# The last experts' tiles: the bias product goes from TensorE to an addition on VectorE, and expert numbers are loaded four at a time

## The chip, the cores and the metric

The kernel runs on one core of one Trainium2 chip. The metric is the device time of one execution in microseconds, as the median of the runs shown. A profile is one execution taken by the hardware profiler, with a time of its own.

## The reference, cut to what matters

Two layers of attention, each followed by a mixture of experts, on 16 x 256 tokens of width 128. The change concerns only the last mixture of experts: each token goes to the one expert with the best gate, and the result, scaled by the gate's share, is added to the token's row.

```python
def _L1_ffn_ref(hidden_states, w_red, wg, w1, b1, w2, b2):
    E, D, F, GATE_DIM = (8, 128, 512, 16)
    ...
    gates = jax.nn.softmax(logits, axis=1)
    idx = jnp.argmax(gates, axis=1)
    scores = jnp.take_along_axis(gates, idx[:, None], axis=1)
    h = jax.nn.gelu(jnp.einsum('td,edf->etf', x, w1) + b1[:, None, :], approximate=False)
    y = jnp.einsum('etf,efd->etd', h, w2) + b2[:, None, :]
    out = jnp.take_along_axis(y, idx[None, :, None], axis=0)[0]
    out = out * scores
x = x + _L1_ffn_ref(_layernorm(x, axis=-1), ...)
```

For a token row x with share s and expert e the output row is x + s (h w2[e] + b2[e]).

## The kernel before, in words

The kernel is written with one hand-ordered program per engine (SP, POOL, VectorE, ScalarE, TensorE) and semaphores between them. Its stages follow each other: first attention, first mixture of experts, second attention with the routing of the last mixture running beside it, and at the end the tiles of the last experts.

While the second attention runs, every token is given a place in a table in HBM that is sorted by expert (POOL, L855). A token's row there has 132 columns: its 128 values, its share (column D), its number, and shift and scale of its layer norm. VectorE then works out a list of 39 tiles of 128 sorted rows (`tile_list`, L1325), in two parts: the first eight tiles after most tokens are counted (slot 278 of the attention's loop), the other 31 at its end. The list holds for each tile the expert's number, in the SBUF tensor `tile_expert`, and the tile's first row, in `tile_row`.

The last stage is software-pipelined over the 39 tiles, with a function `tile_step(j, p)` on each of three engines (VectorE L1365, ScalarE L1629, TensorE L2044), `sorted_rows` on SP (L630) and `store` on POOL (L888). The helper `pipelined` (L149) unrolls the first and last steps in Python and puts the middle into a loop of 4 or 8 steps; for VectorE tiles 3 to 7 are unrolled, tiles 8 to 31 are the loop, in three rounds of eight, and from tile 32 on the steps are unrolled again. Tiles 0 and 1 are begun at given slots of the attention's loop (`READY_AT`, `TURN_AT`, `GELU_AT`, L74), tile 2 right after it. For tile j:

- SP loads the register with the tile's first row (L633) and fetches the rows into `xr[p]`, one of eight buffers (L634).
- VectorE makes `hj`, the normalised rows (L1370). It then loads the tile's expert number from `tile_expert` into a register of its queue with `value_load` (L1376), and copies that expert's weights and biases, 1156 columns, from the table `w_all` that holds all eight experts into one of four buffers `w_own` (L1377), addressed by the register. `w_own` has w1 (512 columns), w2 (512), b1 (4) and b2 (128, broadcast over the partitions).
- TensorE transposes `hj` (L2051), and ScalarE copies the transpose to `hjT` (L1634).
- TensorE, one step later, makes the four up products (L2061), and ScalarE the four Gelus with the bias b1 (L1641).
- TensorE, two steps later, makes the bias product (L2072): a constant matrix `from_first`, ones in row 0 and zeros elsewhere, times the columns b2 of `w_own`. It opens the sum in the PSUM bank, and after the wait for Gelu the four down products (L2075) are added to it. Each f32 product is two instructions.
- VectorE, three steps later, makes `rj` = share times the sum in PSUM plus the row (L1383).
- POOL scatters `rj` to the output rows by token number (L891), and SP waits for that scatter before it reuses `xr[p]` eight tiles later.

So step j of TensorE is the transpose of tile j, the up products of tile j-1 and the down products of tile j-2; step j of VectorE is hj and the copy of tile j and rj of tile j-3. rj waits for TensorE (L1380) and for the store of the tile two before, since `rj` has two buffers (L1382). `from_first` is filled by POOL in the first microseconds (L683 and L685).

The order in VectorE's step before the change, with the queue's load between hj and the copy:

```python
nc.vector.tensor_scalar(hj[:, p % 2], ...).then_inc(hj_done, 1)
if alive(j - 4, TILES):
    dve.wait_ge(down5_mm, j - 3)
...
e = dve.value_load(tile_expert[0:1, bass.ds(j, 1)], min_val=0, max_val=E1 - 1)
nc.vector.tensor_copy(w_own[:, p % 4], w_all[:, bass.ds(e, 1), :]...).then_inc(own_done, 1)
```

Of the kernel before, what the change touches and what calls it, by code (L numbers as in the profile page):

```python
# [13 lines left out]
ALU = mybir.AluOpType  # L14
# [3 lines left out]
P = 128  # L18
BATCH, SEQ, D = 16, 256, 128
# [36 lines left out]
E1, I1, GD = 8, 512, 16  # L56
TILES = NT + E1 - 1
# [5 lines left out]
STATS_PARTS = NT // PART_TILES  # L63
ID_ROW = D + 2
NO_TOKEN = 1 << 20
W_ALL = 2 * I1 + I1 // P + D


EXP_LAG = 25
# [74 lines left out]
def alive(b, n):  # L144

    return not isinstance(b, int) or 0 <= b < n
# [14 lines left out]
def build(nc, t):  # L161
    ctx = ExitStack()
    with ctx:
        _build(nc, t, ctx)


def _build(nc, t, ctx):
    def sb(name, shape, dt=F32):
        return ctx.enter_context(nc.sbuf_tensor(name, shape, dt))

    def sem(name):
        return ctx.enter_context(nc.semaphore(name))

    bank = [ctx.enter_context(nc.psum_tensor(f"bank{n}", [P, 512], F32)) for n in range(8)]
# [29 lines left out]
    alibi = sb("alibi", [P, NH, SEQ + P])  # L204
# [18 lines left out]
    tile_expert = sb("tile_expert", [P, TILES], I32)  # L223
# [1 line left out]
    before_b = sb("before_b", [P, E1], BF16)  # L225
    from_right = sb("from_right", [P, QUAD, E1])
    quad_sum = sb("quad_sum", [P, 3, E1])
    from_first = sb("from_first", [P, P])
    back_row = sb("back_row", [P, E0, CT, 1], U32)
    is_first = sb("is_first", [P, E0, CT])  # L230

# [8 lines left out]
    def carve(shape, dt=F32):  # L240
        n = int(np.prod(shape[1:])) * (2 if dt == BF16 else 4) // 4
        a = arena[:, used[0]:used[0] + n]
        used[0] += n
        assert used[0] <= ARENA, used
        if dt != F32:
            a = a.bitcast(dt)
        if len(shape) > 2:
            names = "abcde"[:len(shape) - 1]
            a = a.rearrange(f"p ({' '.join(names)}) -> p {' '.join(names)}",
                            **{n: m for n, m in zip(names[1:], shape[2:])})  # L250
        return a
# [8 lines left out]
    h = carve([P, 2, QT, D])  # L260
# [78 lines left out]

    used[0] = 0  # L340
    w_all = carve([P, E1, W_ALL])
    w_own = alibi[:].rearrange("p h t -> p (h t)")[:, 0:4 * W_ALL].rearrange("p (a w) -> p a w", a=4)
    xr = carve([P, XR, ROW])
    hj = carve([P, 2, D])
    hjT = carve([P, 2, P])
# [6 lines left out]
    const_zero = sem("const_zero")  # L352
# [109 lines left out]
    tables_in = sem("tables_in")  # L462
# [17 lines left out]
    own_done = sem("own_done")  # L480
# [3 lines left out]
    gelu_done = sem("gelu_done")  # L484
    down5_mm = sem("down5_mm")
    rj_done = sem("rj_done")
    stored = [sem(f"stored{k}") for k in range(2)]


# [24 lines left out]
    def _(sp):  # L514
# [110 lines left out]
        for n, (name, width) in enumerate((("w1", I1), ("w2", I1), ("b1", I1 // P))):  # L625
            at = (0, I1, 2 * I1)[n]
            sp.dma_start(w_all[:, :, at:at + width], t[name]).then_inc(tables_in, 16)
        sp.dma_start(w_all[:, :, 2 * I1 + I1 // P:W_ALL], t["b2"].partition_broadcast(P)).then_inc(tables_in, 16)

# [17 lines left out]
    def _(pool):  # L647
# [32 lines left out]

        nc.gpsimd.memset(empty_row[:], 0.0).then_inc(empty_set, 1)
        pool.wait_ge(empty_set, 1)
        nc.gpsimd.memset(from_first[:], 0.0).then_inc(const_zero, 1)  # L683
        pool.wait_ge(const_zero, 5)
        nc.gpsimd.memset(from_first[0:1], 1.0)  # L685
        nc.gpsimd.memset(empty_row[:, D:D + 1], float(NO_TOKEN))
        nc.gpsimd.memset(empty_row[:, D + 1:D + 2].bitcast(U32), NO_TOKEN).then_inc(empty_set, 1)
        nc.gpsimd.memset(half[:], 0.5)
# [219 lines left out]
    def _(dve):  # L908
# [416 lines left out]
        def tile_list(counted, scratch, lo, hi):  # L1325
# [36 lines left out]
            nc.vector.tensor_scalar(tile_row[:, lo:hi], owner[:, lo:hi], float(P), float(E1 * T - P), ALU.mult, ALU.min).then_inc(slots5_done, 1)  # L1362
            dve.wait_ge(slots5_done, QUADS + 2 if lo else LISTED)

        def tile_step(j, p):  # L1365
            if alive(j, TILES):
                dve.wait_ge(xr_in[p], 16 // XR * (j - p) + 16)
                if alive(j - 2, TILES):
                    dve.wait_ge(trj, j - 1)
                nc.vector.tensor_scalar(hj[:, p % 2], xr[:, p, 0:D], xr[:, p, D + 3:D + 4], xr[:, p, D + 2:D + 3],  # L1370
                                        ALU.mult, ALU.add).then_inc(hj_done, 1)
                if alive(j - 4, TILES):
                    dve.wait_ge(down5_mm, j - 3)
                if isinstance(j, int) and j == 0:
                    dve.wait_ge(tables_in, 80)
                e = dve.value_load(tile_expert[0:1, bass.ds(j, 1)], min_val=0, max_val=E1 - 1)  # L1376
                nc.vector.tensor_copy(w_own[:, p % 4], w_all[:, bass.ds(e, 1), :].rearrange("p a w -> p (a w)")).then_inc(own_done, 1)  # L1377
            c, q2, r = j - 3, (p + 1) % 2, (p - 3) % XR
            if alive(c, TILES):
                dve.wait_ge(down5_mm, c + 1)  # L1380
                if alive(c - 2, TILES):
                    dve.wait_ge(stored[q2], 8 * (c - q2))  # L1382
                nc.vector.scalar_tensor_tensor(out=rj[:, q2], in0=bank[4 + q2][:, 0:D], scalar=xr[:, r, D:D + 1],  # L1383
                                               in1=xr[:, r, 0:D], op0=ALU.mult, op1=ALU.add).then_inc(rj_done, 1)

# [2 lines left out]
        for slot3 in range(FIRST_SLOT, LAST_SLOT):  # L1388
# [47 lines left out]
            if slot3 in READY_AT:  # L1436
                tile_step(READY_AT.index(slot3), READY_AT.index(slot3))
# [3 lines left out]
            for g in range(NG - NGM):  # L1441
                if slot3 == LATER_ADD[g]:
                    later_add(g)

        tile_step(2, 2)
        tile_list(bank[7][:, 0:E1], oh.rearrange("p a t e -> p (a t e)"), XR, TILES)
        pipelined(dve, tile_step, TILES, 3, XR, XR, XR - 1, begin=3)

    @block.scalar
# [239 lines left out]
    def _(pe):  # L1689
# [354 lines left out]
        def tile_step(j, p):  # L2044
            if alive(j, TILES):
                pe.wait_ge(hj_done, j + 1)
                if isinstance(j, int) and j == 0:
                    pe.wait_ge(max3_done, NH * BATCH)
                if alive(j - 2, TILES):
                    pe.wait_ge(hjT_done, j - 1)  # L2050
                nc.tensor.transpose(bank[p % 2][:, 0:P], hj[:, p % 2], ident[:]).then_inc(trj, 1)  # L2051
            c, q, q2 = j - 1, (p - 1) % 4, (p - 1) % 2
            if alive(c, TILES):
                pe.wait_ge(hjT_done, c + 1)
                pe.wait_ge(own_done, c + 1)
                if isinstance(c, int) and c == 0:
                    pe.wait_ge(exp3_done, NH * BATCH)
                if alive(c - 2, TILES):
                    pe.wait_ge(gelu_done, c - 1)
                for f in range(I1 // P):  # L2060
                    last = nc.tensor.matmul(bank[2 + q2][:, P * f:P * f + P], w_own[:, q, P * f:P * f + P], hjT[:, q2],  # L2061
                                            start=True, stop=True)
                last.then_inc(up_mm, 1)
            c, q, q2 = j - 2, (p - 2) % 4, p % 2
            if alive(c, TILES):
                if alive(c - 2, TILES):
                    pe.wait_ge(rj_done, c - 1)
                elif c == 0:
                    pe.wait_ge(po_copied, NH // HG * BATCH)
                else:  # L2070
                    pe.wait_ge(res3_done, BATCH)
                nc.tensor.matmul(bank[4 + q2][:, 0:D], from_first[:], w_own[:, q, 2 * I1 + I1 // P:W_ALL], start=True, stop=False)  # L2072
                pe.wait_ge(gelu_done, c + 1)
                for f in range(I1 // P):
                    last = nc.tensor.matmul(bank[4 + q2][:, 0:D], gj[:, q2, f, :], w_own[:, q, I1 + D * f:I1 + D * f + D],  # L2075
                                            start=False, stop=(f == I1 // P - 1))
                last.then_inc(down5_mm, 1)

        for slot3 in range(FIRST_SLOT, LAST_SLOT):
# [44 lines left out]
            if slot3 in TURN_AT:  # L2124
                tile_step(TURN_AT.index(slot3), TURN_AT.index(slot3))
# [3 lines left out]
        nc.tensor.matmul(bank[7][:, 0:E1], ones_b[:], before_b[:], start=True, stop=True).then_inc(count5_mm, 1)  # L2129

        pipelined(pe, tile_step, TILES, 2, 4, 4, 3, begin=2)


# [44 lines left out]
```

## Time and profile before

| | |
|---|---|
| median of 3 runs | 827.2 us (824.84 to 828.62) |
| profiled execution, its own time | 830.42 us |
| its span, first to last instruction | 828.7 us |
| TensorE products, busy | 759.7 us (92%) |
| VectorE busy | 496.5 us (60%) |
| ScalarE busy | 413.8 us (50%) |
| POOL busy | 444.3 us (54%) |
| mean granted TensorE clock | 0.955 of full speed |

How to read it: times in the views are microseconds from the span's start. PE is TensorE's products, PEld its loads of stationary operands, which run ahead of the products and show the pace of issue; the ends of products are modelled, so a busy PE is not PE at its peak. DVE is VectorE, ACT ScalarE. A letter q behind an engine's name (DVEq) is its queue: loads of registers, register arithmetic, waits, which do not count as busy. An entry such as `[0.51 <-PE bank L2075]` gives the engine's idle time before the instruction and what ended it; "issue" is time in which it waited for nothing that the profile shows. PEclk is the granted clock of TensorE in a stretch, 1.00 for 2.4 GHz and 0.50 for 1.2 GHz.

### The profile page before, as it was taken

Reading aid. Unit: us, or ns where it says so; the run is one execution under the profiler, and the core shown is the slowest. Engines: PE = TensorE matmul, PEld = TensorE weight load, DVE = VectorE, ACT = ScalarE, POOL = GpSimd, SP = SyncE. Lnnn points to the kernel's source line nnn. Section 1 sums busy time; section 2 is a strip of 40 time slices with the busy share of each in tenths; the row PEclk is TensorE's granted clock in tenths of the full one; section 3 lists DMA queues with packets and bytes.
Section 4 is the critical chain, followed back from the end, with each engine's and each line's share of the span. In section 5 each row is a group of like instructions: output and inputs, shape, how many; then the busy total and the mean of one; then the engine's idle time right before and its main releaser. Section 6 shows DMA issues by size and latency. Waiting matters only on the chain.

```text
span 828.7 us, 17912 instructions
## 1 busy us (share of the span) xinstructions
PE 759.7 (92%) x5345; PEld 534.0 (64%) x5345; DVE 496.5 (60%) x1825; ACT 413.8 (50%) x1023; POOL 444.3 (54%) x741
## 2 busy tenths in 40 slices
PE   4898989999999999988889999999999899689994
PEld 3787936666578687735555566666566454389994
DVE  4898364442222323242877888988898674466661
ACT  3575232222232323133256777877777677446662
POOL 5411405777572342435355576878678455455663
PEclk9899599999999999999988999999999999779998
DMA  9999999311102423123755544455554404312220
GB/s 247 204 237 187 189 187 176 117 52 52 46 18 73 125 83 113 37 67 82 144 103 101 104 105 105 111 118 106 117 109 94 80 16 166 108 40 62 55 58 14
DMA packets 102941, 87.13 MB, mean 105 GB/s; under 512 B 8157, under 2 KB 93360, under 8 KB 100700
## 3 DMA queue, kind: packets, MB, share of 16 engines
q1 hardware_dynamic: 96444, 74.62, 44.6%
q0 software_dynamic: 5600, 11.16, 4.4%
q8 instruction: 36, 0.59, 0.3%
q10 hardware_dynamic: 816, 0.39, 0.2%
q14 instruction: 45, 0.37, 0.2%
HBM read 43.67 MB, written 42.05 MB: 103 GB/s over the span
## 4 chain that ended last, share of the span: by engine, by line
PE 64%; POOL 11%; DVE 11%; issue 5%; DMA 4%; ACT 3%; POOLq 0%; SPq 0%; ACTq 0%; DVEq 0%
PE bank L1792 9%; PE bank L1793 8%; PE bank L1815 5%; PE bank L1976 5%; PE bank L1844 4%; PE bank L2061 4%; PE bank L2075 4%; POOL arena L843 4%; PE bank L1927 4%; PE bank L1955 4%; DMA arena<-arena 3%; PE bank L1868 2%; PE bank L1766 2%; DVE rt L1222 1%; POOL sorted_rows L855 1%
## 5 line engine op out<-in xcount | busy, mean ns | idle before, releaser
L1532 ACT ACTIVATE arena<-bank 128x512 f32<-128x512 f32 x256 | 151.4, 596 | 46.4 <-PE bank L1955 20.3
L1126 DVE TENSOR_TENSOR arena<-arena,bank 128x320 f32<-128x320 f32 (+1 forms) x112 | 64.1, 573 | 158.5 <-ACT arena L1502 158.4
L1502 ACT ACTIVATE arena<-bank 128x320 f32<-128x320 f32 (+1 forms) x112 | 56.5, 506 | 170.0 <-PE bank L1793 170.0
L1222 DVE CUSTOM_DVE_ANT_0 rt<-bank,alibi 128x256 f32<-128x256 f32 x288 | 109.4, 420 | 20.3 <-PE bank L1927 17.4
L1955 PE MATMUL bank<-arena 81*128 81x256 bf16 x512 | 105.2, 278 | 9.5 <-DMA arena<-arena 6.6
L1927 PE MATMUL bank<-arena 72*128 72x256 bf16 (+1 forms) x512 | 101.0, 279 | 4.9 <-DVE arena L1222 3.4
L1792 PE MATMUL bank<-arena 128*128 128x320 f32 (+1 forms) x224 | 98.4, 521 | 2.4 <-DVE arena L1126 2.4
L843 POOL TENSOR_TENSOR arena<-arena 128x234 f32<-128x234 f32 (+2 forms) x192 | 83.8, 469 | 25.5 <-ACT arena L1532 25.4
L1793 PE MATMUL bank<-arena 128*128 128x320 f32 (+1 forms) x224 | 94.4, 503 | 0.0
L1217 DVE TENSOR_REDUCE arena<-bank 128x2 f32<-128x512 f32 x112 | 76.4, 688 | 22.6 <-PE bank L1927 21.9
L719 POOL DMA_INDIRECT xg_rows<-arena,slot x64 | 61.8, 966 | 52.2 <-DVE slot L1084 33.0
L1976 PE MATMUL bank<-arena 128*32 128x256 f32 x1024 | 84.5, 405 | 0.0
L1927 PEld LDWEIGHTS bank<-arena 72*128 72x128 bf16 (+1 forms) x512 | 39.4, 100 | 64.0 <-issue 28.3
L782 POOL DMA_INDIRECT back_rows<-arena,back_row x40 | 39.7, 991 | 68.1 <-DVE arena L1154 58.3
L891 POOL DMA_INDIRECT out_x<-arena x39 | 48.3, 1239 | 36.1 <-DVE arena L1383 23.3
L1955 PEld LDWEIGHTS bank<-arena 81*128 81x128 bf16 x512 | 48.5, 100 | 25.0 <-DMA arena<-arena 8.3
L1793 PEld LDWEIGHTS bank<-arena 128*128 128x128 f32 x224 | 42.9, 192 | 33.6 <-issue 23.5
L1792 PEld LDWEIGHTS bank<-arena 128*128 128x128 f32 x224 | 36.5, 190 | 41.5 <-DVE arena L1126 32.5
L1641 ACT ACTIVATE arena<-bank,alibi 128x128 f32<-128x128 f32 x156 | 44.5, 368 | 25.0 <-PE bank L2061 25.0
L1815 PEld LDWEIGHTS bank<-arena 128*128 128x128 f32 x384 | 43.7, 192 | 4.6 <-issue 2.4
L1815 PE MATMUL bank<-arena 128*128 128x128 f32 x384 | 44.0, 276 | 1.4 <-DVE arena L1126 1.4
L2061 PE MATMUL bank<-arena,alibi 128*128 128x128 f32 x312 | 43.6, 286 | 0.0
(292 smaller groups left out, 1456.9 us busy)
## 6 DMA issues: line engine op xcount, KB each, us to landing
sorted_rows<-empty_row SPq DMA_DIRECT2D x1, 16896.0 KB
arena<-qk_parts SPq DMA_DIRECT2D x60, 192.0 KB
qk_parts<-arena SPq DMA_DIRECT2D x16, 384.0 KB, 2.8
back_rows<-empty_row SPq DMA_DIRECT2D x1, 4096.0 KB, 35.2
arena<-back_rows SPq DMA_DIRECT2D x16, 256.0 KB, 2.7
arena<-in_w SPq DMA_DIRECT2D x2, 2048.0 KB
arena<-qk_parts SPq DMA_DIRECT2D x30, 128.0 KB
xg_rows<-empty_row SPq DMA_DIRECT2D x1, 2600.0 KB, 24.3
```

The lines of the kernel that those rows point to most:

```text
L843: last = nc.gpsimd.tensor_tensor(pr, pr, factor[:, h - FULL, first - P * k:SEQ - P * k], ALU.mult)
L1126: nc.vector.tensor_tensor(out, sil[:, k, 0:out.shape[1]], bank[4 + k][:, 0:out.shape[1]], ALU.mult).then_inc(hid_done, 1)
L1217: nc.vector.tensor_reduce(nmax3[:, c % 2, :, h], bank[n % 2][:].rearrange("p (u k) -> p u k", u=QT), AX, ALU.max, negate=True).then_inc(ma ...
L1222: last = nc.vector.tensor_tensor_reduce(biased[n % 2 * QT + u], bank[n % 2][:, SEQ * u:SEQ * u + SEQ], alibi[:, h, P * (1 - u):P * (1 - u) ...
L1532: nc.scalar.activation(prT3[:, n % PR].rearrange("p k t -> p (k t)"), bank[2 + n % 2][:], ACT.Exp).then_inc(exp3_done, 1)
L1792: nc.tensor.matmul(bank[2 + k][:, 0:width], wg, rhs, start=True, stop=True)
L1793: nc.tensor.matmul(bank[4 + k][:, 0:width], wu, rhs, start=True, stop=True).then_inc(gu_mm, 1)
L1815: last = nc.tensor.matmul(bank[6 + q][:, D * j:D * j + D], hidden[:, q, f, P * j:P * j + P], w_sd[:, f, :], start=(f == 0), stop=(f == 7))
L1927: last = nc.tensor.matmul(bank[n % 2][:, SEQ * u:SEQ * u + SEQ], qs[0:rows, c % RING, h, P * u:P * u + P], ks[0:rows, c % RING, h, :], sta ...
L1955: last = nc.tensor.matmul(out, ks[0:KALL, c % RING, h, P * k:P * k + P], qs[0:KALL, c % RING, h, :], start=True, stop=not biases)
L1976: last = nc.tensor.matmul(bank[4][TILE * j:TILE * j + TILE, 0:SEQ], v3[:, c % VRING, u, HG * k + j, :], prT3[:, (HG * g + j) % PR, u, :], ...
L2061: last = nc.tensor.matmul(bank[2 + q2][:, P * f:P * f + P], w_own[:, q, P * f:P * f + P], hjT[:, q2], start=True, stop=True)
```

## The change

VectorE adds share times b2 to the rows in `xr[p]` itself, right after hj, reading b2 from the resident table `w_all` at an address from the expert's register. rj then takes the sum of the down products alone and the rows with the bias in them. The copy to `w_own` leaves b2 out (1028 columns), the bias product on TensorE is gone, and the first down product opens the sum. Every fourth step loads the expert numbers of four tiles ahead of everything else in it. A new semaphore `biased5` makes rj wait for the addition of its tile. The wait for the weights' tables of tile 0 stands ahead of the first load. `from_first` and its two fills are gone.

```diff
@@ -63,7 +63,8 @@
-W_ALL = 2 * I1 + I1 // P + D
+W_OWN = 2 * I1 + I1 // P
+W_ALL = W_OWN + D
@@ -339,7 +339,7 @@
-    w_own = alibi[:].rearrange("p h t -> p (h t)")[:, 0:4 * W_ALL].rearrange("p (a w) -> p a w", a=4)
+    w_own = alibi[:].rearrange("p h t -> p (h t)")[:, 0:4 * W_OWN].rearrange("p (a w) -> p a w", a=4)
@@ -680,9 +681,6 @@
-        nc.gpsimd.memset(from_first[:], 0.0).then_inc(const_zero, 1)
-        pool.wait_ge(const_zero, 5)
-        nc.gpsimd.memset(from_first[0:1], 1.0)
@@ -1362,24 +1360,33 @@
+        experts = {}
+
         def tile_step(j, p):
             if alive(j, TILES):
+                if isinstance(j, int) and j == 0:
+                    dve.wait_ge(tables_in, 80)
+                if p % 4 == 0:
+                    for k in range(4):
+                        if alive(j + k, TILES):
+                            experts[k] = dve.value_load(tile_expert[0:1, bass.ds(j + k, 1)], min_val=0, max_val=E1 - 1)
+                e = experts[p % 4]
                 dve.wait_ge(xr_in[p], 16 // XR * (j - p) + 16)
                 if alive(j - 2, TILES):
                     dve.wait_ge(trj, j - 1)
                 nc.vector.tensor_scalar(hj[:, p % 2], xr[:, p, 0:D], xr[:, p, D + 3:D + 4], xr[:, p, D + 2:D + 3],
                                         ALU.mult, ALU.add).then_inc(hj_done, 1)
+                nc.vector.scalar_tensor_tensor(out=xr[:, p, 0:D], in0=w_all[:, bass.ds(e, 1), 2 * I1 + I1 // P:W_ALL].rearrange("p a w -> p (a w)"),
+                                               scalar=xr[:, p, D:D + 1], in1=xr[:, p, 0:D], op0=ALU.mult, op1=ALU.add).then_inc(biased5, 1)
                 if alive(j - 4, TILES):
                     dve.wait_ge(down5_mm, j - 3)
-                if isinstance(j, int) and j == 0:
-                    dve.wait_ge(tables_in, 80)
-                e = dve.value_load(tile_expert[0:1, bass.ds(j, 1)], min_val=0, max_val=E1 - 1)
-                nc.vector.tensor_copy(w_own[:, p % 4], w_all[:, bass.ds(e, 1), :].rearrange("p a w -> p (a w)")).then_inc(own_done, 1)
+                nc.vector.tensor_copy(w_own[:, p % 4], w_all[:, bass.ds(e, 1), 0:W_OWN].rearrange("p a w -> p (a w)")).then_inc(own_done, 1)
             c, q2, r = j - 3, (p + 1) % 2, (p - 3) % XR
             if alive(c, TILES):
                 dve.wait_ge(down5_mm, c + 1)
                 if alive(c - 2, TILES):
                     dve.wait_ge(stored[q2], 8 * (c - q2))
+                dve.wait_ge(biased5, c + 1)
                 nc.vector.scalar_tensor_tensor(out=rj[:, q2], ...)
@@ -2069,11 +2076,10 @@
-                nc.tensor.matmul(bank[4 + q2][:, 0:D], from_first[:], w_own[:, q, 2 * I1 + I1 // P:W_ALL], start=True, stop=False)
                 pe.wait_ge(gelu_done, c + 1)
                 for f in range(I1 // P):
                     last = nc.tensor.matmul(bank[4 + q2][:, 0:D], gj[:, q2, f, :], w_own[:, q, I1 + D * f:I1 + D * f + D],
-                                            start=False, stop=(f == I1 // P - 1))
+                                            start=(f == 0), stop=(f == I1 // P - 1))
```

## Rows read from the trace of the kernel before

**Rows 1.** The chain of waits in the last stage: start, length, what; first and last pair.

```profile
741.40 0.89 PE bank L2061 x8
742.51 0.89 PE bank L2075 x8
...
811.33 0.89 PE bank L2061 x8
812.45 0.89 PE bank L2075 x8
```

**Rows 2.** Timeline of one step: start, length, engine, line, operation, operands [idle before].

```profile
766.45 0.14 PEld L2051 LDWEIGHTS bank<-ident,arena 128*128 128x128 f32 x1
...
766.85 0.35 DVE L1383 SCALAR_TENSOR_TENSOR arena<-bank,arena 128x128 f32<-128x128 f32 x1 [0.39 <-PE bank L2075]
...
767.12 0.34 DVE L1370 TENSOR_SCALAR arena<-arena 128x128 f32<-128x128 f32 x1
767.45 0.30 PEld L2072 LDWEIGHTS bank<-alibi,from_first 128*128 128x128 f32 x2
...
767.67 0.97 PEld L2075 LDWEIGHTS bank<-alibi,arena 128*128 128x128 f32 x8
767.76 1.14 ACT L1641 ACTIVATE arena<-bank,alibi 128x128 f32<-128x128 f32 x4 [0.62 <-PE bank L2061]
...
767.81 0.76 DVE L1377 COPY alibi<-arena 128x1156 f32 x1 [0.35 <-issue]
768.08 1.35 POOL L891 DMA_INDIRECT out_x<-arena  x1 [0.75 <-issue]
768.56 0.14 PEld L2051 LDWEIGHTS bank<-ident,arena 128*128 128x128 f32 x1
...
768.90 0.35 DVE L1383 SCALAR_TENSOR_TENSOR arena<-bank,arena 128x128 f32<-128x128 f32 x1 [0.33 <-PE bank L2075]
```

**Rows 3.** VectorE's queue at lines 1376 and 1377: count, duration min/median/max in ns, first and last start.

```profile
L1376 DVEq FUSED_REGOPS  x63: 53/190/210, 720.9 to 809.6; - x63
L1376 DVEq TENSOR_LOAD <-tile_expert x39: 300/305/556, 720.3 to 809.3; - x39
L1376 DVEq SEQ_ASSERT  x39: 23/23/35, 721.1 to 809.8; - x39
...
L1377 DVEq FUSED_REGOPS  x39: 57/57/71, 721.2 to 809.9; - x39
```

**Rows 4.** Timeline of VectorE in the second attention: two additions of the same kind.

```profile
440.00 0.61 DVE L1189 SCALAR_TENSOR_TENSOR xw<-arena,gate_w,xw 128x128 f32<-128x128 f32 x2
```

**Rows 5.** Timeline where the tiles start.

```profile
720.36 0.32 DVE L1370 TENSOR_SCALAR arena<-arena 128x128 f32<-128x128 f32 x1
...
720.73 0.33 PE L2051 MATMUL bank<-ident,arena 128*128 128x128 f32 x1 [1.38 <-DVE arena L1370]
...
722.83 0.26 ACT L1634 ACTIVATE arena<-bank 128x128 f32<-128x128 f32 x1
722.98 0.48 ACT L1598 ACTIVATE arena<-xw 128x128 f32<-128x128 f32 x1
...
723.52 0.69 PE L2010 MATMUL bank<-ident,arena 128*128 128x128 f32 x2 [2.46 <-ACT arena L1598]
...
735.19 0.33 PE L2051 MATMUL bank<-ident,arena 128*128 128x128 f32 x1 [1.89 <-DVE arena L1370]
```

**Rows 6.** Busy time by windows: length, engines (instructions), PEclk, DMA share, GB/s.

```profile
733.00:736.40 3.40, 1.51 (x14) 1.33 (x13) 2.84 (x9) 0.28 (x1) 1.38 (x2) 1.00 0.12 40
736.40:739.80 3.40, 3.40 (x19) 3.40 (x18) 2.15 (x6) 1.42 (x5) 1.07 (x2) 0.50 0.09 24
```

**Rows 7.** Waits of VectorE from 700 us on: total, times, longest; then one DMA issue.

```profile
DVE arena L1383 <- PE bank L2075: 14.5, 26, 1.8
...
DVE arena L1383 <- DMA out_x<-arena: 4.2, 6, 1.2
...
xg_rows<-arena,slot POOLq DMA_INDIRECT x64, 2.3
```

**Rows 8.** Timeline of POOL in the first microseconds.

```profile
4.48 0.20 POOL L683 MEMSET from_first<- 128x128 f32 x1
...
6.89 0.25 POOL L665 TENSOR_SCALAR rstd<-mean_var 128x4 f32<-128x4 f32 x1 [0.66 <-DVE mean_var L925]
```

More of the change, by code:

```diff
@@ L227, in _build @@
     quad_sum = sb("quad_sum", [P, 3, E1])
-    from_first = sb("from_first", [P, P])
     back_row = sb("back_row", [P, E0, CT, 1], U32)
@@ L486, in _build @@
     rj_done = sem("rj_done")
+    biased5 = sem("biased5")
     stored = [sem(f"stored{k}") for k in range(2)]
```

## The prediction

> **What bounds the kernel now.** The change touches only the last stage, the experts' tiles, and the first view is the chain of waits in that stage. From 741 us to 812 us it is TensorE alone, the up product (L2061) and the down product (L2075) in turn, 34 times [rows 1]; nothing else ends last. A timeline of one step then gives its parts [rows 2]. One step runs from one load of the transpose's weights (L2051) to the next, 766.45 to 768.56, about 2.12 us. Inside it the bias product (L2072) issues at 767.45 and the down product at 767.67: the bias product holds the array for 0.22 us. It fills no gap: the Gelu that the down product waits for ended 0.9 us earlier, as the one that starts at 767.76 ends at 768.90 and its down product issues one step after 767.67. So the stage is bound by TensorE's issue and each microsecond taken from it counts, as long as nothing else becomes late.
>
> The candidate for that is VectorE. Its last instruction of a step, rj (L1383), waits for TensorE: 14.5 us in 26 waits, and 4.2 us in six waits for the output store [rows 7]. rj starts 0.34 us after a step's end (768.56 to 768.90), and the tile's normalisation hj (L1370) follows 0.27 us later (766.85 to 767.12) [rows 2]. TensorE takes hj as the first thing of the step after the running one: hj starts at 767.12 and could start as late as 768.2, since from its start to the transpose TensorE needs 0.37 us (720.36 to 720.73) [rows 5]. The slack of hj is about 1.07 us.
>
> **What the change removes.** Two passes of 0.11 us a step on TensorE, 0.22 us. The step becomes 1.90 us, four steps 7.6 us for 8.5 us, if nothing is late: 0.86 us per four tiles, 8.4 us over 39 tiles. The copy (L1377) shrinks from 1156 to 1028 columns, 0.76 us to about 0.68 us by columns. The load of an expert number moves from the copy to every fourth tile. The two fills of from_first are hidden, as POOL afterwards waits 0.66 us for VectorE [rows 8]; with that cover gone the two cost 0.4 us, twice the 0.20 us of the row.
>
> **What it adds on VectorE's data path.** One addition of 128 columns per tile. The nearest row is the same operation on SBUF operands, two of them in 0.61 us, so each further one takes about 0.26 us [rows 4]; that is the lower end, as a register address makes nothing shorter, and the upper end adds the 0.057 us address op with its hand-over, 0.1 us [rows 3]. I take 0.27 us: VectorE's row of work is then rj 0.27, hj 0.27, addition 0.27, copy 0.68 us, 1.5 us of 1.90 us. It fits, and the addition itself costs nothing as long as TensorE's step covers it. The wait for biased5 ahead of rj is for an addition three tiles back and always met. Queued behind the wait is rj, for which POOL's store waits.
>
> **What it adds on VectorE's queue.** Here is the cost. Loading one number takes four items in order: an address op of 0.057 us (24 of the row's 63 register ops are such, the short ones; tiles with fixed addresses have none), the load 0.305 us, the bounds arithmetic 0.190 us, the assertion 0.023 us, 0.575 us by the records [rows 3]. They run in the queue that also issues VectorE's instructions, and the hand-overs between items come on top: from the start of rj at 766.85 to the start of the copy at 767.81 there are 0.96 us [rows 2]; the queue passes in them one such load, the copy's address op of 0.057 us and the starts of rj and hj, at least 0.1 us. So one load costs between 0.575 and 0.80 us; I take 0.70 us, four items with a hand-over of 0.03 us each. Today hj is issued **before** its tile's load, and the load runs while hj computes and VectorE would wait anyway. After the change four loads stand **before** hj of every fourth tile and behind rj, whose wait for TensorE blocks the queue. Four of them: 2.8 us (2.3 to 3.2).
>
> The path of such a tile, from the end of a TensorE step to the transpose: 0.34 us to rj, 0.2 us into and out of the loads, 2.8 us of loads, 0.37 us from hj to TensorE, 3.7 us. TensorE's own step covers 1.90 us. It stands still for 1.8 us, once per four tiles, against 0.86 us gained: **+0.95 us per group**. Break-even is a load of 0.46 us, and no stall at all below 0.25 us.
>
> Late next is the store. The rj held up behind the loads comes 0.8 us after the start of TensorE's late step (hj, addition and copy stand before it). Its store starts 1.23 us after rj (766.85 to 768.08) [rows 2] and lands 2.3 us after its issue if it is like the nearest indirect store [rows 7], or later: today rj of tiles two apart follow each other at two steps, 4.24 us, and some wait for it [rows 7]. With 3.75 us in all it lands at 4.6 us, while rj two tiles on is due at 4.1 us (0.34 us after the second step's end): 0.5 us late, of which I count half, 0.25 us a group, between 0 and 0.5 us. So 1.2 us for the six groups of the loop (tiles 8 to 28). Tiles 4 and 32 are unrolled with fixed addresses, four address ops less: 0.85 us each. Tile 36 loads three: 0.2 us. The last three steps of TensorE have no loads, -0.4 us. **Sum 8.7 us**; 4.3 us with loads of 0.575 us, 12.2 us with 0.80 us.
>
> **The start.** Tile 0 loads four numbers too, before its hj at 720.36. Its transpose comes 2.7 us later, at 723.4. ScalarE's copy of it (L1634 at 722.83) stands in ScalarE's order ahead of the second half of a normalisation (L1598 at 722.98), for which TensorE's transpose L2010 at 723.52 waits, and that chain leads to the routing of the last batch and the list of tiles [rows 5]. The copy then starts near 723.8, so L2010 is 1.2 us late; tile 2 loses its load there, worth 0.2 us. **+1.0 us**, between 0 and 1.3 us.
>
> **The clock.** After TensorE's pause of 1.89 us before 735.19 [rows 5] the granted clock fell from 1.00 to 0.50 (2.4 to 1.2 GHz) for the 3.4 us from 736.4 to 739.8 us [rows 6]. The pauses forecast here are of that length. Such a fall does half the work in its 3.4 us, so it costs 1.7 us where TensorE has work throughout. If half of the nine pauses lead to a fall, half of that hidden where the next pause shrinks in turn, that is 3.8 us, rounded down to **+3.5 us**; ends 0 and, with all nine, 7 us.
>
> **Sum:** 8.7 + 1.0 + 3.5 = 13.2 us. The profiled execution took 830.42 us (span 828.7 us, 1.7 us around it), 3.2 us over the median 827.2 us; it becomes 843.6 us, and the median **840 us**.
>
> **Rivals.** (1) *Loads overlap, and the change is faster.* If the queue starts a load without waiting for the one before, four cost little more than one, hj is not late, and TensorE's 0.22 us decide: 8.4 us less, 819 us. Then the output store is next: two steps are 3.8 us against 3.5 to 4.2 us from rj to a landed store [rows 7], which would leave 6 us or less, 821 us. It decides from under 0.46 us per load. Against it: each load is followed by its own bounds arithmetic and assertion (39 of each) [rows 3], which need the loaded value before the next load's turn. Chance 0.12. The Trainium skill speaks for this rival: its page "DMA: Bandwidth & Descriptors", section "Latency and other measured facts", gives a load of a register a floor of about 600 ns that the compiler amortises by unrolling four times. By it a row of four would cost one floor, under the break-even, and the time would be the 819 to 821 us above. The trace shows 305 ns for the load itself, half of that floor, and no two loads in a row, so whether a row of four shares anything is not shown.
>
> (2) *Half price.* Loads of 0.40 to 0.52 us, because the checks of one run beside the load of the next: gain and pause cancel, 825 to 830 us. Chance 0.10.
>
> (3) *Slower, but the clock holds.* The pauses are as forecast but the clock stays at 1.00 through them, as a pause splits differently than at 735: 8.7 + 1.0, 837 us. Chance 0.28. The product L2072 being hidden anyway is no case: TensorE has no wait in the stage [rows 1].
>
> **How the numbers follow.** Forecast 0.50, rivals 0.12, 0.10, 0.28. 0.5% (4.1 us) is about what a measurement of this kernel can tell from no change. Faster by more: rival 1, 0.12. Within: most of rival 2, 0.09. Slower: 0.79. The range for 8 in 10 takes in the forecast with its ends (4.3 + 0 + 0 to 12.2 + 1.3 + 7 us above the median, 831.5 to 847.7 us, the last 1.7 us left out, as three upper ends at once), rival 3, and the upper part of rival 2: 826 to 846 us.
>
> **What would show it.** Right: pauses of TensorE before L2051, released by hj, once per four tiles and 1.5 to 2.2 us each; in the source view of the load's line, loads of about 0.305 us in blocks of four; hj of these tiles about 3 us after rj; the three other steps 1.90 us; dips of the granted clock in the stage; the chain with VectorE at every fourth tile. Wrong: blocks of four under 1.8 us, an even step of 1.9 to 2.0 us, or rj waiting for the output store in most steps.

## The result and the profile after

The changed kernel takes a median of **843.6 us** (840.87 to 844.62, four runs), the kernel before 827.7 us in the same session: ratio 1.0186, 95% interval 1.0143 to 1.0229. It is slower by about 16 us. The profiled execution of the changed kernel has a span of 842.8 us for 828.7 us before, and a mean clock of 0.944 for 0.955.

First the page: the chain that ended last, by engine and by line.

```profile
PE 62%; DVE 12%; POOL 10%; issue 6%; DMA 3%; DVEq 3%; ACT 3%; POOLq 0%; SPq 0%; ACTq 0%
PE bank L1799 9%; PE bank L1800 9%; PE bank L1822 5%; PE bank L1983 5%; PE bank L1851 4%; PE bank L1934 4%; POOL arena L841 4%; PE bank L1962 4%; PE bank L2068 3%; PE bank L2081 3%; DMA arena<-arena 3%; DVEq L1372 2%; DVE rt L1220 2%; PE bank L1875 2%; PE bank L1773 1%
```

The loads of expert numbers (now L1372) have a place in that chain, as work of VectorE's queue: 2% of the span. Before, the chain in the stage was TensorE alone [rows 1]. The chain through one step with loads, tile 12, shows it (start, length, what; the rest of the four loads stands in the part left out):

```profile
754.92 0.09 DVE arena L1390
755.01 0.03 issue
755.05 0.32 DVEq L1372
755.36 0.03 issue
755.40 0.19 DVEq L1372
755.59 0.03 issue
755.62 0.02 DVEq L1372
755.64 0.04 issue
755.68 0.07 DVEq L1372
755.75 0.03 issue
755.78 0.33 DVEq L1372
...
757.93 0.35 DVE arena L1377
...
758.41 0.33 PE bank L2058
```

A load of 0.32 us, its bounds arithmetic 0.19 us, the assertion 0.02 us and the next address 0.07 us run one after the other, with 0.03 us between them. One load begins 0.73 us after the one before (755.05, 755.78), the others 0.71 to 0.74 us. Nothing of the four overlaps. The timeline of the same step, for comparison with [rows 2]:

```profile
754.45 0.14 PEld L2058 LDWEIGHTS bank<-ident,arena 128*128 128x128 f32 x1
...
754.92 0.35 DVE L1390 SCALAR_TENSOR_TENSOR arena<-bank,arena 128x128 f32<-128x128 f32 x1 [0.46 <-PE bank L2081]
...
757.93 0.34 DVE L1377 TENSOR_SCALAR arena<-arena 128x128 f32<-128x128 f32 x1 [2.66 <-issue]
758.19 0.34 DVE L1379 SCALAR_TENSOR_TENSOR arena<-arena 128x128 f32<-128x128 f32 x1
758.40 0.14 PEld L2058 LDWEIGHTS bank<-ident,arena 128*128 128x128 f32 x1 [1.97 <-issue]
758.41 0.33 PE L2058 MATMUL bank<-ident,arena 128*128 128x128 f32 x1 [1.79 <-DVE arena L1377]
758.46 0.69 DVE L1383 COPY alibi<-arena 128x1028 f32 x1
```

hj (L1377) starts 3.01 us after rj (L1390) for 0.27 us before, "issue" ahead of it means VectorE's queue, and TensorE's step (L2058 to L2058) is 3.95 us. The addition (L1379) follows hj after 0.26 us and the copy takes 0.69 us. The loads' line in the source view, to set beside [rows 3] (count, duration min/median/max in ns):

```profile
L1372 DVEq FUSED_REGOPS  x60: 57/190/210, 720.2 to 820.8; - x60
L1372 DVEq TENSOR_LOAD <-tile_expert x39: 297/305/555, 719.6 to 820.4; - x39
L1372 DVEq SEQ_ASSERT  x39: 23/23/35, 720.4 to 821.0; - x39
```

And VectorE's waits in the stage (total, times, longest), for [rows 7]: hj now waits nine times for the queue; rj waits for the output store twice, at the last two tiles (829.65 and 830.96 us), before six times.

```profile
DVE arena L1377 <- issue: 22.8, 9, 3.3
DVE arena L1390 <- PE bank L2081: 16.4, 26, 2.1
DVE arena L1390 <- DMA out_x<-arena: 2.8, 2, 1.8
```

The clock fell twice inside the stage. Windows of it (stretch, length, then PE, PEld, DVE, ACT, POOL busy, granted clock, DMA share, GB/s):

```profile
761.60:768.40 6.80, 4.76 (x43) 4.57 (x41) 2.56 (x7) 3.75 (x14) 3.19 (x3) 1.00 0.19 53
768.40:775.20 6.80, 6.18 (x29) 6.15 (x30) 4.07 (x11) 1.92 (x7) 1.86 (x2) 0.50 0.12 31
...
782.10:785.50 3.40, 3.40 (x18) 3.40 (x18) 1.61 (x5) 1.35 (x5) 1.10 (x1) 0.50 0.14 39
```

At 0.50 (1.2 GHz) the two steps after tile 16 took 3.58 and 3.16 us for 2.00 and 1.90 us after other such tiles, the two after tile 20 took 3.37 and 2.15 us: 2.8 and 1.6 us, **4.5 us** together.

**Where the 14.1 us of span went.** From the last statistics of the normalisation (BATCH_NORM_AGGREGATE) to hj of tile 3, called the start below: 14.50 us before, 15.75 after, +1.25 us. From hj of tile 3 to the last rj, called the stage: 82.12 before, 95.60 after, +13.5 us. The rest is -0.7 us of earlier work. Within the stage, read from the starts of the transposes' weight loads:

| steps of TensorE | before | after | after, what it is made of |
|---|---|---|---|
| four steps from tile 8, 12 or 28 | 8.48 | 9.78, 9.74, 9.76 | 3.95 to 3.98, 2.00, 1.90, 1.90 |
| from tile 24 (first of a pass of the loop) | 8.48 | 10.47 | 4.68 in place of 3.95 |
| from tile 16 (first of a pass, then the low clock) | 8.48 | 13.46 | 4.82, 3.58, 3.16, 1.90 |
| from tile 20 (then the low clock) | 8.48 | 11.35 | 3.93, 3.37, 2.15, 1.90 |
| from tile 32 (fixed addresses) | 8.48 | 9.63 | 3.84, 2.00, 1.90, 1.90 |
| three from tile 36 (three loads) | 6.36 | 6.42 | 2.67, 1.85, 1.90 |
| four from tile 4 | 10.07 | 8.93 | before with a low clock at 736.4 to 739.8 [rows 6], after without |

So tiles 8 to 38 take 80.6 us for 65.7 us: +14.9 us, of which 4.5 us is the clock, 1.55 us the first tiles of the loop's second and third pass (0.85 and 0.7 us) and 8.9 us the loads against the gain on TensorE. Tiles 4 to 7 give 1.1 us back, the tail 0.3 us.

### The profile page after: what moved, and what is told of

The parts are those of the page before. It is cut to its first block, busy times and chain, and to the rows that moved or that the text cites. A ratio compares the mean times of both kernels' runs of the same rounds, so it can differ in the third digit from the quotient of the medians.

```text
span 842.8 us, 17888 instructions
## 1 busy us (share of the span) xinstructions
PE 758.8 (90%) x5267; PEld 531.1 (63%) x5267; DVE 500.6 (59%) x1864; ACT 411.1 (49%) x1023; POOL 437.0 (52%) x739
## 4 chain that ended last, share of the span: by engine, by line
PE 62%; DVE 12%; POOL 10%; issue 6%; DMA 3%; DVEq 3%; ACT 3%; POOLq 0%; SPq 0%; ACTq 0%
PE bank L1799 9%; PE bank L1800 9%; PE bank L1822 5%; PE bank L1983 5%; PE bank L1851 4%; PE bank L1934 4%; POOL arena L841 4%; PE bank L1962 4%; PE bank L2068 3%; PE bank L2081 3%; DMA arena<-arena 3%; DVEq L1372 2%; DVE rt L1220 2%; PE bank L1875 2%; PE bank L1773 1%
## 5 line engine op out<-in xcount | busy, mean ns | idle before, releaser
L889 POOL DMA_INDIRECT out_x<-arena x39 | 41.4, 1062 | 57.0 <-DVE arena L1390 44.0
L2068 PE MATMUL bank<-arena,alibi 128*128 128x128 f32 x312 | 46.2, 296 | 0.0
```

## Experiments

The theory, Q: loads in VectorE's queue ahead of hj cost 0.7 us each and hold TensorE up. Rivals: V, the addition makes VectorE the bound; S, the output store is the bound. Times below are medians, each with its ratio to the kernel before on the same chip. Stage and start are as defined above; the stages ahead differ between profiled executions (the last statistics fall between 713 and 723 us), so short stretches are compared by those two.

**One load per tile, behind hj.** The change with its loads where the kernel before has them.

```diff
-                if p % 4 == 0:
-                    for k in range(4):
...
+                e = dve.value_load(tile_expert[0:1, bass.ds(j, 1)], min_val=0, max_val=E1 - 1)
                 nc.vector.scalar_tensor_tensor(out=xr[:, p, 0:D], ...)
```

> The change with one part undone: each tile loads its own expert number behind hj, ahead of the addition, so no load stands ahead of hj. Theory Q (four loads in a row in VectorE's queue hold hj of every fourth tile): the pauses of TensorE of 1.3 to 2.2 us vanish, hj is back 0.27 us after rj in every step, and the time falls from 843.6 us to 819 to 824 us, below the kernel before, since TensorE's step is 1.90 us. Rival V (the addition with a register address makes VectorE the bound): no change, 838 us or more, with an even step over 2.2 us. Rival S (the output store bounds the stage as soon as TensorE gets shorter): about 825 to 828 us, with rj waiting for the store in most steps.

822.0 us, ratio 0.995 (0.992 to 0.998); stage 77.45, start 14.68 us. Tiles 8 to 38 take 61.6 us. The same number of loads and the same addition, and the kernel is faster than before: place and grouping of the loads are what costs, and the addition is not the bound.

**The kernel before with four loads ahead.** The bias product stays on TensorE, no addition; only the loads move.

```diff
+                if p % 4 == 0:
+                    for k in range(4):
+                        if alive(j + k, TILES):
+                            experts[k] = dve.value_load(tile_expert[0:1, bass.ds(j + k, 1)], min_val=0, max_val=E1 - 1)
+                e = experts[p % 4]
                 dve.wait_ge(xr_in[p], 16 // XR * (j - p) + 16)
...
-                e = dve.value_load(tile_expert[0:1, bass.ds(j, 1)], min_val=0, max_val=E1 - 1)
```

> The kernel before with one part of the change alone: four expert numbers loaded ahead of hj of every fourth tile; the bias product stays on TensorE, the copy has 1156 columns, nothing is added on VectorE. Theory Q: TensorE pauses once per four tiles for 3.2 us of path (rj to hj) plus 0.7 us less its own step of 2.12 us, some 1.6 to 1.8 us, nine times, plus 1.2 us at the start: 842 to 850 us, slower than the whole change. Rival V: 827 to 829 us, as nothing of the addition is in it. Rival S: 827 to 830 us.

843.1 us, ratio 1.018 (1.014 to 1.022); start 15.77, stage 96.4 us. Its waits of hj, and the window of its stage with the clock:

```profile
DVE arena L1379 <- issue: 21.0, 8, 3.2
...
736.50:829.20 92.70, 80.85 (x698) 78.53 (x697) 44.53 (x106) 50.96 (x180) 35.67 (x37) 1.00 0.17 46
```

The loads' place alone makes the kernel as slow as the whole change. Steps with loads take 3.82 to 3.96 us in the loop (4.38 at the first tile of its second and third pass) and the next 2.22, four steps 10.3 us for 8.48. It was expected to be slower than the whole change. The clock makes up for that: here it stayed at 1.00 from 736.5 us on, after pauses of 1.7 us (3.82 less 2.12) for the changed kernel's 2.05 us, while the two falls in the changed kernel's stage cost 4.5 us.

**No loads.** Every tile uses expert 0 at a fixed address, so that this part of the computation (which expert's bias and weights) is left out; apart from the loads all engines do the same work.

```diff
-                if p % 4 == 0:
...
-                e = experts[p % 4]
+                e = 0
```

> The change without any load of an expert number: every tile takes weights and biases of expert 0 at a fixed address, so the expert's choice is left out of the last mixture. It shows the ceiling of the change. Theory Q: no pauses, a step of 1.90 to 1.97 us, 819 to 822 us. Rival V: over 835 us. Rival S: the step stays near 2.1 us with rj waiting for the store, 825 to 828 us.

819.5 us, ratio 0.989 (0.985 to 0.993); stage 76.0, start 15.66 us. Tiles 8 to 38 take 59.0 us, 1.90 us a step: the step of 1.90 us is there once nothing holds it up. rj waits 12.2 us for the output store in 11 waits, more often than in the changed kernel. The start is long for another reason, told in the last section.

**Each number one tile ahead, behind the copy.** Only the first tile of a pass through the loop loads its own.

```diff
+                if p == 0:
+                    experts[0] = dve.value_load(tile_expert[0:1, bass.ds(j, 1)], min_val=0, max_val=E1 - 1)
+                e = experts[p]
...
+                if p + 1 < XR and alive(j + 1, TILES):
+                    experts[p + 1] = dve.value_load(tile_expert[0:1, bass.ds(j + 1, 1)], min_val=0, max_val=E1 - 1)
```

> The whole change, but each number is loaded one tile ahead, behind the copy's issue, where the queue has nothing to do until rj (only the first tile of eight loads its own number, behind its hj). Theory Q: the loads run beside the copy and cost nothing, so the time is that of the kernel without loads within 2 us, 819 to 824 us, and below the kernel that loads behind hj by 0 to 2 us. Rival V: over 835 us. Rival S: 825 to 828 us.

821.4 us, ratio 0.990 (0.987 to 0.993); stage 78.1, start 14.81 us, tiles 8 to 38 59.5 us. The 39 loads are all there, and these tiles take 0.4 us more than with none at all: the queue passes the loads while VectorE's data path copies. The output store is now what rj waits for:

```profile
DVE arena L1390 <- DMA out_x<-arena: 16.2, 15, 2.7
```

**Two loads ahead of every second hj.** Near break-even by the theory.

```diff
-                if p % 4 == 0:
-                    for k in range(4):
+                if p % 2 == 0:
+                    for k in range(2):
```

> The change with its loads two at a time ahead of hj of every second tile, not four ahead of every fourth. Theory Q (loads queue one behind the other at about 0.68 us each, as the changed kernel showed): from a step's end to the transpose 0.34 + 0.27 + 1.37 + 0.37 = 2.35 us against a TensorE step of 1.90 us, a pause of 0.4 to 0.5 us per two tiles, against 0.43 us gained on the bias product. So gain and pause cancel: stage (hj of tile 3 to the last rj) 81.5 to 85 us, 826 to 830 us in all; steps of 1.90 and 2.3 to 2.4 us in turn, no fall of the clock in the stage. Rival T (the number of loads counts, wherever they stand, 39 in all): as the changed kernel, about 840 us. Rival N (a short row hides wholly in the slack): as with one load behind hj, 821 to 823 us.

831.2 us, ratio 1.006 (1.003 to 1.009), somewhat over the 826 to 830 us of theory Q; the other two fall. Stage 85.8 us, above by 0.8 us. In the loop a step with two loads takes 2.41 to 2.85 us (3.1 to 3.4 at a pass's first tile), where 2.3 to 2.4 was expected: rj starts 0.47 us after the step's end, not 0.34, and the fixed-address pairs from tiles 34 and 36 take 2.05 us. No fall of the clock after 738.3 us.

**Four output buffers.** The version with each number one tile ahead, and four rj in place of two.

```diff
-    rj = carve([P, 2, D])
+    rj = carve([P, 4, D])
...
-                    dve.wait_ge(stored[q2], 8 * (c - q2))
+                    dve.wait_ge(stored[(p + 1) % 4], 4 * (c - (p + 1) % 4) + before[(p + 1) % 4])
```

> The version with each number loaded one tile ahead, behind the copy (821.4 us, its stage 78.1 us), and with four output buffers rj in the place of two, so that a store has four steps to land. Theory S (in that version the output store is the bound: rj waits 16.2 us for it in 15 waits): the waits of rj for the store go, steps of 1.90 us throughout but at the loop's first tiles, stage 75.0 to 76.5 us, 818.5 to 820 us in all. Rival (rj waits for the store without holding TensorE up, the loads and the loop's branches set the rest): waits go, stage 77.5 to 78.5 us, 821 us.

819.4 us, ratio 0.990 (0.986 to 0.994); stage 73.6 us, below the range given. The waits for the store are gone; rj waits for TensorE:

```profile
DVE arena L1391 <- PE bank L2082: 14.8, 29, 1.5
```

Tiles 8 to 38 take 58.8 us, 1.90 us each. Of the 4.4 us by which the stage is shorter than with two buffers, only 0.7 us lies there (59.5 to 58.8); 2.3 us lies behind the last transpose, where the last two rj follow after 1.79 and 1.56 us for 2.35 and 3.01 us, and 1.5 us is tiles 4 to 7, where the low clock lasted until 737.9 us in the one and 735.5 us in the other. Against the kernel before, the two versions have the same ratio: the measured times don't tell them apart.

**The start alone.** In the changed kernel, tiles 0 to 3 load their own number behind their hj; four at a time from tile 4 on.

```diff
+                first = isinstance(j, int) and j < 4
-                if p % 4 == 0:
+                if p % 4 == 0 and not first:
...
+                if first:
+                    experts[p] = dve.value_load(tile_expert[0:1, bass.ds(j, 1)], min_val=0, max_val=E1 - 1)
```

> The change, but tiles 0 to 3 load their own number behind their hj, one each; from tile 4 on four at a time as in the change. Theory Q (tile 0's four loads delay its transpose, and with it ScalarE's copy, which stands ahead of the normalisation that leads to the list of tiles): from the last BN_AGGREGATE to hj of tile 3 it takes 14.4 to 14.8 us for the changed kernel's 15.75, stage from hj of tile 3 to the last rj 94 to 97 us as before, span 1 us shorter, 842 us. Rival (the start is longer by something else of the change: the addition, the narrower copy): 15.5 to 15.8 us remain.

Start 14.71 us for 15.75: the delay is that of tile 0's loads. The time can't show it: the one run took 849.2 us, because the last statistics already came 3.3 us later than in the changed kernel's profile (722.85 to 719.60) and a low clock from 738.9 to 745.7 us made the stage 98.0 us. The two falls inside the loop came at the same tiles as in the changed kernel.

**Four loads behind hj.** One instruction later than in the change.

```diff
-                if p % 4 == 0:
...
                 nc.vector.tensor_scalar(hj[:, p % 2], ...)
+                if p % 4 == 0:
...
```

> The change with the four loads of every fourth tile moved by one instruction, behind its hj and ahead of its addition. Theory Q: hj of that tile is on time, its copy and the next rj and hj are late instead: from a step's end 0.34 + 0.27 + 0.27 + 2.75 of loads + 0.27 + 0.69 = 4.6 us to the next rj, hj 0.27 us later and 0.37 us to TensorE, 5.2 us against two steps of 3.80 us: a pause of about 1.4 us per four tiles in place of 1.86, and the start without its delay. So 0.4 to 0.5 us less in each of eight groups and 1.2 us less at the start: stage 90 to 93 us, 837 to 839 us in all. Rival H (only hj was held up, whatever stands behind it is covered): stage 76 to 79 us, 820 to 822 us. Rival T (the number of loads counts, wherever they stand): as the changed kernel, 843 us.

832.1 us, ratio 1.006 (1.002 to 1.010); stage 88.0, start 14.28 us. Faster than the 837 to 839 us of theory Q. Timeline around tile 12's loads:

```profile
754.76 0.34 DVE L1372 TENSOR_SCALAR arena<-arena 128x128 f32<-128x128 f32 x1
755.74 0.14 PEld L2058 LDWEIGHTS bank<-ident,arena 128*128 128x128 f32 x1
...
757.54 0.35 DVE L1379 SCALAR_TENSOR_TENSOR arena<-arena 128x128 f32<-128x128 f32 x1 [2.45 <-issue]
...
758.68 0.33 DVE L1372 TENSOR_SCALAR arena<-arena 128x128 f32<-128x128 f32 x1
...
759.07 0.14 PEld L2058 LDWEIGHTS bank<-ident,arena 128*128 128x128 f32 x1 [1.35 <-DVE arena L1372]
```

hj of the tile (L1372 here) is on time and the next one is late: the pause moves one step on and is 1.43 us (3.33 less 1.90), the 1.4 us expected. Four steps take 8.98 us for 9.76. The stage is 2 us below the 90 to 93 us expected: the expectation had started from the changed kernel's stage with both falls of the clock in it, 4.5 us, and here the clock did not fall after 739.4 us. The profiled run took 836.5 us; the further 4 us from it to the median of 832.1 us are not explained by its trace.

**Product kept, same order of loads and buffers.** The kernel before with the loads one tile ahead and four output buffers, beside the version with four buffers on one chip; they differ only in where the bias is added.

```diff
+                if p == 0:
+                    experts[0] = dve.value_load(tile_expert[0:1, bass.ds(j, 1)], min_val=0, max_val=E1 - 1)
+                e = experts[p]
                 nc.vector.tensor_copy(w_own[:, p % 4], w_all[:, bass.ds(e, 1), :].rearrange("p a w -> p (a w)")).then_inc(own_done, 1)
```

> The kernel before (bias product on TensorE, no addition on VectorE, copy of 1156 columns) with the same order of loads and the same four output buffers as the version of 819.4 us: each number loaded one tile ahead, behind the copy. So that the two differ only in where the bias is added. Theory G (the bias product is worth 0.22 us a step wherever nothing else is late, and the addition is free): steps of 2.12 us throughout, stage 81.5 to 82.5 us against 73.6 us, so 8 to 9 us slower than that version, that is as fast as the kernel before, 825 to 828 us. Rival B (the gain of that version came from the loads' place and the buffers): this version is faster than the kernel before by 3 us or more, 819 to 823 us.

> The version of 819.4 us once more, beside the one that keeps the bias product, on the same chip. Theory G: 8 to 9 us faster than that one, 817 to 820 us, stage 73.6 us and all steps 1.90 us again. Rival B: within 3 us of it.

With the product 826.5 us, ratio 0.9994 (0.997 to 1.002); without it 819.0 us, ratio 0.992 (0.988 to 0.995). The difference is 7.5 us, a little under the 8 to 9 us expected, and the stage with the product, 80.2 us, is also below its 81.5 to 82.5 us. Tiles 8 to 38 take 65.7 us with it, exactly as before, and 58.8 us without: **6.9 us, 31 steps of 0.22 us**. The loads of the transpose's weights at tiles 7 and 38, with the product and then without:

```profile
741.40 0.14 PEld L2058 LDWEIGHTS bank<-ident,arena 128*128 128x128 f32 x1
...
807.09 0.14 PEld L2058 LDWEIGHTS bank<-ident,arena 128*128 128x128 f32 x1
```

```profile
747.16 0.14 PEld L2059 LDWEIGHTS bank<-ident,arena 128*128 128x128 f32 x1
...
805.93 0.14 PEld L2059 LDWEIGHTS bank<-ident,arena 128*128 128x128 f32 x1
```

Waits of rj in the version that keeps the product:

```profile
DVE arena L1390 <- PE bank L2082: 30.0, 36, 1.8
```

Loads and buffers give the kernel before nothing, as it waits for TensorE anyway; the moved bias is worth all of the gain, once its loads are out of the way. Both versions without the product that load one tile ahead are faster than the kernel before and than the changed one.

## Why the prediction held, and where it was off

- **What it removes**, 0.22 us a step of TensorE: confirmed by itself, 2.12 to 1.90 us, 6.9 us over 31 steps. The copy was taken at 0.68 us and took 0.69.
- **The addition costs nothing**: confirmed. The copy starts 0.27 us after it (758.19 to 758.46), the 0.27 us taken, and with loads out of the way the steps are 1.90 us.
- **The loads**, 0.70 us each and in series: 0.71 to 0.74 us from one to the next. The path from a step's end to the transpose was put at 3.7 us and was 3.95 us: the 0.34 us to rj were 0.47 us in these steps and the 0.37 us from hj to TensorE 0.47 us. The pause is 2.05 us for 1.8, and the step after it 2.00 us.
- **The store**: this term failed. +0.25 us a group was counted for it, and no group shows a wait put down to it: the two waits of 2.8 us are those of the last two tiles. The rj that the forecast had late, two steps on, starts 0.42 us into its step (762.30 to 762.72) for 0.32 us with four output buffers, and TensorE's step there stays at 1.90 us. In its place stand the 0.25 us more on the path and 0.10 us in the step behind the pause. These 0.10 us are TensorE's own: from the transpose's weights to those of the up product 0.22 us pass there (758.40 to 758.62) for 0.11 us one step on (760.40 to 760.51), and the kernel before with four loads ahead has the same 2.22 us for 2.12. So the sum per group, +1.27 us for 1.2 us, came near by luck. At tile 32 it is 1.15 us for 0.85, and from tile 36 to the last rj -0.2 us as forecast.
- **A term that was missed**: at the first tile of a pass through the loop the queue also passes the branch, ahead of the loads. The chain before tile 16:

```profile
765.01 0.07 DVE arena L1390
...
765.11 0.06 DVEq L155
765.17 0.28 issue
765.45 0.08 DVEq L155
...
765.57 0.32 DVEq L1372
```

  The loop (L155) takes 0.46 us from 765.11 to 765.57. Before it hid in hj's slack; behind it come now the loads. hj comes 3.53 and 3.60 us after rj at tiles 16 and 24, for 3.01 us at tile 12; the kernel before with four loads ahead pays the same 0.55 us there (4.38 us a step for 3.83). The rest of the +0.85 and +0.7 us is rj itself, 0.35 and 0.13 us later in its step than at tile 12. Ahead of it VectorE's queue stands idle for 0.40 us at tile 16 (764.62 to 765.01); what holds it there the trace doesn't show.
- **The start**: +1.0 us was forecast, +1.25 measured, by the chain named in the prediction. Rows of the changed kernel, to set beside [rows 5]:

```profile
722.33 0.37 DVE L1377 TENSOR_SCALAR arena<-arena 128x128 f32<-128x128 f32 x1 [2.58 <-issue]
...
722.75 0.47 PE L2058 MATMUL bank<-ident,arena 128*128 128x128 f32 x1 [4.01 <-DVE arena L1377]
...
723.26 0.28 ACT L1641 ACTIVATE arena<-bank 128x128 f32<-128x128 f32 x1 [1.31 <-PE bank L2058]
723.43 0.48 ACT L1605 ACTIVATE arena<-xw 128x128 f32<-128x128 f32 x1
...
723.97 0.69 PE L2017 MATMUL bank<-ident,arena 128*128 128x128 f32 x2 [0.75 <-ACT arena L1605]
```

- **The clock**: +3.5 us was forecast from half of nine pauses. There were two falls, not four or five, but one lasted 6.8 us, twice the length assumed, and they cost 4.5 us. The size came near by luck, from a count that was wrong in both factors. The prediction also left out that the fall of before at 736.4 us might not come back; tiles 4 to 7 were 1.1 us shorter for that. What makes the clock fall after one pause and not after another stays open: the kernel before with four loads ahead had six pauses of 1.7 to 2.3 us and no fall, the one with four loads behind hj none either after six pauses of 1.43 to 2.2 us, while the kernel with the start changed had its two falls in the loop at the same tiles as the changed kernel.
- **From the profile to the median**: of the 3.6 us by which the median came out above 840 us, 2.2 us lie here. The forecast took off the 3.2 us by which the profiled execution of before stood above its median; the changed kernel's profiled execution, 844.6 us for the 843.6 us forecast, is only 1.0 us above its own.
- **The rivals**: overlapping loads (rival 1) and half price (rival 2) are excluded by the chain above, and rival 3 by the falls. That the gain would be 819 to 821 us if the loads cost nothing held: 819.5 us without loads and 819.0 to 821.4 us with loads hidden. The rule of the Trainium skill weighed there (page "DMA: Bandwidth & Descriptors", section "Latency and other measured facts": a floor of about 600 ns for a register's load, amortised by unrolling four times) is not borne out here: a load takes 305 ns, from one load to the next it is 0.71 to 0.74 us with the checks, and four in a row take four times one.

## What to carry to other kernels

In this kernel the instructions of VectorE's queue (loads of registers, their checks, branches) were free or nearly so while the data path had work issued ahead of them: one load a tile behind the copy left the steps at 1.90 us (with four output buffers). Between a wait and the instruction that another engine waits for they cost their full length, 3.0 us for four. Grouping them saved nothing, as they run one after another: it only added their lengths at one place, beyond the slack of that place. In another kernel, look at where in the queue such instructions stand. When a change looks slower, move its side work before giving it up: here the same edit, with each number loaded behind the previous tile's copy, gained 1% where the grouped loads lost 1.9%.

## What the runs showed of the hardware

POOL's small operations took longer beside VectorE's work in SBUF. In the kernel without loads, VectorE's additions and copies run at once behind hj at the start, and beside them POOL's operations of two columns took 0.78 and 1.52 us:

```profile
713.98 0.78 POOL L795 TENSOR_SCALAR xw<-arena 128x2 f32<-128x2 f32 x1
714.00 0.69 DVE L1377 COPY alibi<-arena 128x1028 f32<-128x1028 f32 x1
...
714.85 1.52 POOL L797 TENSOR_TENSOR xw<-xw,minus_half 128x2 f32<-128x2 f32 x1
...
715.12 0.69 DVE L1377 COPY alibi<-arena 128x1028 f32<-128x1028 f32 x1
```

In the changed kernel, where VectorE's queue is in its four loads at that moment, the same two took 0.22 and 0.70 us; with one copy beside it, in the kernel before, the second took 0.99 us, and with one load behind hj, where an addition and a copy fall beside it, 1.24 us. ScalarE's second half of the normalisation waits for these operations. Without loads it starts 3.8 us after the last statistics (717.24 us), for 2.7 us in the kernel before; in the changed kernel it is 3.8 us too, there because of the loads. That is why the start without loads is 15.66 us, no shorter than with them. The Trainium skill, page "GPSIMD Engine Reference", section "Architecture", says that GpSimd's read and write port to SBUF is shared with VectorE; the trace agrees in direction, though no run here counts the accesses.

A fall of the clock was not always 3.4 us long: in the stage of the changed kernel one lasted 6.8 us (768.4 to 775.2).
